# The order of maxima and scores in layer 3, and the place where layer 1 takes up the next heads' weights

## The diff under test

For layer 3 the second half of the maxima of each pair of steps is put ahead of the pair's second score, so that over two pairs the order score, maxima, score, maxima becomes maxima, score, score, maxima. For layer 1 the item `arrive` comes 18 steps into the group and no longer 12, eight steps after the fetch; the key and value products of the next group follow it.

```diff
@@ class Attention
     EAGER = False
     APART = False
+    MIRRORED = False
+    ARRIVE = 12
...
-            if ahead and x >= start + 12:
+            if ahead and x >= start + self.ARRIVE:
...
                 items += one + ps[:half] + carried + turns + eager(ys[:-1]) + [("values", x), ("values", x + 1)]
-                items += mid + eager(ys[-1:]) + two + ps[half:]
+                items += mid + eager(ys[-1:]) + (ps[half:] + two if self.MIRRORED else two + ps[half:])
...
 class NormedAttention(WideAttention):
-    EAGER = True
+    EAGER = MIRRORED = True
...
@@ class LatentAttention(SummedAttention)
+    ARRIVE = 18
     LEAD, NW = 4, 8
```

## What the kernel has to compute

```python
# layer 1: 8 heads of 32, 2048 queries and keys, no mask
q = x @ Wq.T;  c = x @ Wkv_down.T;  k = c @ Wk_up.T;  v = c @ Wv_up.T
out = softmax(q @ k.T * 32 ** -0.5) @ v @ Wo.T
# layer 3: 16 heads of 64; -999 on the last key for the first query
q = ln(x) @ Wq + bq;  k = ln(x) @ Wk + bk;  v = ln(x) @ Wv + bv
p = softmax(q @ k.T / sqrt(128) + mask)
h = (p @ v) @ Wo + bo + x
```

## Baseline

| | |
|---|---|
| median of 3 runs | 5134.28 us (5130.05 to 5134.71) |
| profiled execution, its own time | 5135.65 us |
| span of the profile | 5134.3 us |
| mean granted clock | 0.944 |
| TensorE busy | 4538.7 us, 88% |
| VectorE busy | 3153.6 us, 61% |
| ScalarE busy | 2497.0 us, 49% |
| GpSimd busy | 2307.4 us, 45% |
| layer 3, 3800 to 5000 us: TensorE busy in each 200 us | 196.44 to 199.27 us, clock 1.00 |
| layer 1, 1700 to 2200 us: TensorE / GpSimd busy in each 100 us | 76.59 to 84.84 / 68.56 to 92.97 us |

### One profiled run, no edit

One profiled execution on the slowest core, in us unless ns is written; L12 is line 12 of the kernel. 1 busy time (PEld: TensorE's weight loads), 2 busy tenths in 40 slices (PEclk: granted clock), 3 DMA queues, 4 the chain that ended last, 5 costly groups with the idle time before them and its releaser, 6 DMA issues. The chain is left out here.

```text
span 5134.3 us, 68804 instructions
## 1 busy us (share of the span) xinstructions
PE 4538.7 (88%) x27376; PEld 2216.5 (43%) x27376; DVE 3153.6 (61%) x4182; ACT 2497.0 (49%) x3814; POOL 2307.4 (45%) x1317
## 2 busy tenths in 40 slices
PE   5999999987887778869799999978799999999997
PEld 3444444445654333424322322224455555555554
DVE  4656565636765777762477777842465655566564
ACT  2344444446664555643266666641244444444443
POOL 0455555558762587880100000000166666666674
PEclk8999999988997899989799999988799999999998
DMA  1000000001110000000000000000000000000000
GB/s 33 3 3 3 3 3 3 3 27 35 32 32 12 2 2 2 1 24 1 3 2 2 1 2 1 1 9 1 12 1 3 3 1 3 3 3 1 3 1 9
DMA packets 61954, 36.81 MB, mean 7 GB/s; under 512 B 36308, under 2 KB 53888, under 8 KB 61376
## 3 DMA queue, kind: packets, MB, share of 16 engines
q1 hardware_dynamic: 61632, 32.41, 2.5%
HBM read 22.03 MB, written 1.05 MB: 4 GB/s over the span
## 5 line engine op out<-in xcount | busy, mean ns | idle before, releaser
L795 DVE TENSOR_REDUCE L_part<-banks 128x2 f32<-128x1024 f32 (+2 forms) x1600 | 1881.3, 1189 | 965.7 <-PE banks L646 826.7
L780 ACT ACTIVATE L_weights<-banks 128x1024 f32<-128x1024 f32 (+1 forms) x1600 | 1580.1, 1000 | 1058.9 <-PE banks L678 818.1
L704 PE MATMUL banks<-L_weights,L_V 128*32 128x512 f32 (+3 forms) x6400 | 1489.2, 602 | 2.7 <-ACT L_raw L729 1.8
L1002 POOL TENSOR_TENSOR L_wsum<-L_wsum,L_weights 128x1024 f32<-128x1024 f32 (+3 forms) x436 | 965.5, 2214 | 54.3 <-ACT L_weights L780 2.5
L985 POOL TENSOR_TENSOR L_wsum<-L_wsum,L_two 128x1024 f32<-128x1024 f32 x246 | 589.6, 2397 | 846.0 <-DVE L_two L969 842.7
L704 PEld LDWEIGHTS banks<-L_weights,L_V 128*64 128x64 f32 (+1 forms) x6400 | 282.6, 123 | 450.7 <-issue 396.0
L678 PE MATMUL banks<-L_QH,L_KH 64*128 64x512 f32 (+3 forms) x1664 | 432.1, 453 | 18.1 <-issue 8.7
L2523 POOL MEMSET F_xr<- 128x16 f32 x1 | 0.1, 126 | 933.5 <-POOLq L97 933.5
L646 PE MATMUL banks<-L_KH,L_QH 64*128 64x512 f32 (+3 forms) x1664 | 371.4, 428 | 31.4 <-ACT L_weights L780 17.4
L678 PE MATMUL banks<-L_QL,L_KH 64*128 64x512 f32 (+3 forms) x1664 | 372.0, 382 | 0.0
L678 PE MATMUL banks<-L_QM,L_onesrow 64*128 64x512 f32 (+3 forms) x1664 | 371.4, 380 | 0.0
(11 more groups left out here) (447 smaller groups left out, 5913.6 us busy)
## 6 DMA issues: line engine op xcount, KB each, us to landing
F_early<-F_V SPq DMA_DIRECT2D x63, 128.0 KB, 2.3
F_tab<-xpos SPq DMA_DIRECT2D x8, 512.0 KB, 4.2
F_h<-L_ffn_h_w SPq DMA_DIRECT2D x2, 1024.0 KB, 8.5
F_wqkv<-L_ffn_wqkv SPq DMA_DIRECT2D x2, 768.0 KB
L_cos<-rope_cos SPq DMA_DIRECT2D x1, 1024.0 KB, 4.7
L_sin<-rope_sin SPq DMA_DIRECT2D x1, 1024.0 KB, 6.7
out<-X SPq DMA_DIRECT2D x1, 1024.0 KB, 5.1
F_z<-F_x SPq DMA_DIRECT2D x32, 31.8 KB
```

The lines of the kernel that those rows point to most:

```text
L704: mm = pe.e.matmul(O[r, c:BANK], self.V[g % 2][:, kt, h, :], self.W[x % self.NW][:, y, c:BANK], start=kt < starts, stop=kt >= tiles - starts)
L780: act.e.activation(self.W[x % self.NW][:, :, c:BANK], self.banks(it)[:, :, c:BANK], ACT.Exp, scale=self.scale).then_inc(self.exped, 1)
L795: dve.e.tensor_reduce(self.part[n % 3][:, pr, j, p, :], self.banks(it)[:, :, 0:wide], AX.X, ALU.max).then_inc(self.mx_read, 1)
L1002: pool.e.tensor_tensor(acc[:, :, c:BANK], acc[:, :, c:BANK], W[:, :, c:BANK], ALU.add).then_inc(self.summed, 1)
```

## Forecast, written ahead of the run

TensorE was taken to bound layer 3, so a change there counts only where TensorE waits. The sum was 5134.3 - 16 (layer 3) - 12 (layer 1) = 5106 us, range 5070 to 5130.

## Measured

New time over old: 0.9951, so close to no change.

The changed kernel takes 5108.01 us (median of 5 runs, 5106.56 to 5115.49) against 5134.28 us before: a ratio of 0.9951, 95% interval 0.994 to 0.9962, so 0.5% faster. The forecast was 5106 us.

The account below looks back on a forecast made before the run.

Parts of the forecast that it names:

- The old wait: Layer 3: second maxima stand until the first score's exponential is read out; 0.21 us, 201 times in 1,300 us, about 44 us.
- The new wait behind a query or key product: Layer 3: VectorE makes the product's low part before reducing; about 0.65 us, 0.45 us more than before, about 40 pairs, 18 us lost.
- The sum of layer 3: Layer 3: some 34 us won in 160 pairs against 18 us lost in about 40, giving about 16 us.
- the gain in the other pairs: Layer 3: the other 160 pairs, without a query or key product last, usually wait for nothing and win some 34 us.
- The strongest way to the other side: Layer 3: 0.65 us also in 128 pairs adding two weight tiles, 83 us more, about 5189 us; slower by over 0.2%: 0.11.
- Layer 1, 12 us forecast: Layer 1: three more half-tile pairs, 3.7 us each, cover a 5.9 us wait for the next heads' weights; 12 us given back.
- the third wait: Layer 1: besides two TensorE stops for weights, 11.7 us in all, a third arrival probably costs about the same.
- run dry in the stop: Layer 1: GpSimd, busy 70 to 83%, runs out of work while TensorE stands, so little is made up later.

## Review

### Why the prediction was right, and where a term was off

The forecast was 5106 us, with about 16 us from layer 3 and 12 us from layer 1. The measured time is 5108.01 us against 5134.28 us (ratio 0.9951, 0.994 to 0.9962). The attention computes half tiles two at a time, as a pair, and the maxima for a later chunk in two lots beside them. The main cause of the gain is that in layer 3 the second lot, the second maxima, no longer waits for ScalarE to read the first score's banks (an ordinary pair of half tiles got 0.23 us shorter): with the new order in layer 3 alone the kernel took 5117.36 us against 5138.18 us on the same chip, and that layer's attention 1355.1 us from first to last score, against 1375.3 us before and 1355.5 us with the whole change. The rest is layer 1's: its weights are taken up later, the two waits of 11.7 us for them are gone, and its attention took 576.8 us in place of 585.6 us.

- **The old wait, 0.21 us a pair.** The distance from the last score term to the value product was read as 0.79 us with the wait and 0.58 us without. After, an ordinary pair shows 0.57 us (4378.64 to 4379.21). Right for such a pair. It mattered that the profile's "0.40 us idle" of the weight loads was not taken for the loss: over 201 waits that would have been 85 us, twice what was there to win.
- **The new wait behind a query or key product, 0.65 us in about 40 pairs.** Read ahead from three durations: the product, VectorE's low part, VectorE's reduction. The trace after shows 1.25 us from score term to value product in such a pair, 0.46 us more than the 0.79 us of before, where 0.45 us was forecast. The pairs are 44. With the old order kept in those 44 alone the kernel took 5085.58 us (ratio 0.99, 0.9886 to 0.9915), and layer 3's attention 1335.7 us in place of 1355.5 us: 19.8 us given away, forecast 18 us.
- **The sum of layer 3, 16 us forecast, 19.8 us measured.** The term that was too small is the gain in the other pairs: 34 us forecast, as 160 pairs at 0.21 us, against 39.4 us in 155 pairs, 0.25 us each. An ordinary pair gains 0.23 us from one value product to the next, 4.61 us before (upper two lines) and 4.38 us after (lower two):

```profile
4409.60 1.94 PE L704 MATMUL banks<-L_weights,L_V 128*64 128x512 f32 x8
...
4414.21 1.94 PE L704 MATMUL banks<-L_weights,L_V 128*64 128x512 f32 x8
```

```profile
4379.21 1.94 PE L706 MATMUL banks<-L_weights,L_V 128*64 128x512 f32 x8
...
4383.59 1.94 PE L706 MATMUL banks<-L_weights,L_V 128*64 128x512 f32 x8
```

Thirty pairs with two maxima and a part of the output projection ("join") of an earlier chunk gain 0.35 us each. In one of them the distance from score term (4424.10) to value product (4424.99) was 0.89 us before. The forecast priced every pair by the ordinary one.
- **The strongest way to the other side**, that the new wait would also fall in pairs in which VectorE adds two weight tiles, did not happen. In such a pair the add ends at 4381.80, the maxima's reduction runs from 4381.72 to 4382.93, and the second maxima start at 4383.23 with no idle time before them. Outside the 44 pairs none got longer by more than 0.12 us.
- **Layer 1, 12 us forecast, 8.8 us in the trace.** The step that failed is the third wait, which was thought probable: the profile before has two, of 5.8 and 5.9 us, and none at the first arrival. Of three waits, 17.6 us, the forecast gave back 12 us, 68%; 8.8 us of the 11.7 us that there were are 75%, so this share was about right. Its reason was only half right. GpSimd was to run dry in the stop; it did so behind it. The timeline before, around the first stop of TensorE (1865.9 to 1871.7):

```profile
1863.72 5.69 POOL L1002 TENSOR_TENSOR L_wsum<-L_wsum,L_weights 128x1024 f32<-128x1024 f32 x2
...
1869.38 1.26 POOL L932 TENSOR_TENSOR SACC<-SACC,L_divided 128x512 f32<-128x512 f32 x1
...
1870.60 2.35 POOL L985 TENSOR_TENSOR L_wsum<-L_wsum,L_two 128x1024 f32<-128x1024 f32 x1
...
1871.75 0.79 PE L678 MATMUL banks<-L_QA,L_KA 64*128 64x512 f32 x2 [5.82 <-DMA L_Wv<-L_attn_Wv_up]
...
1873.09 4.92 POOL L1002 TENSOR_TENSOR L_wsum<-L_wsum,L_weights 128x1024 f32<-128x1024 f32 x2
...
1873.32 1.93 PE L704 MATMUL banks<-L_weights,L_V 128*32 128x512 f32 x8
...
1880.51 2.36 POOL L985 TENSOR_TENSOR L_wsum<-L_wsum,L_two 128x1024 f32<-128x1024 f32 x1 [2.50 <-DVE L_two L969]
```

GpSimd works through the stop and then stands for 2.50 us; in the changed kernel the same add (at 1875.99) follows without a wait. That the part of a stop that cost nothing was absorbed by work in hand is likely and not shown.
- **Other numbers of layer 1.** Its attention was said to take 470 us, 3.7 us for each of 128 pairs; the trace before has 585.6 us from first to last score, 4.6 us a pair. GpSimd's share was given as 70 to 83%; in the five stretches of 100 us it was 69 to 93%. Neither changes the forecast: three more pairs cover a wait of 5.9 us either way.

That a wait costs time in layer 1 was shown by moving it alone: with the products in their new places and TensorE waiting right at the fetch, layer 1's attention took 594.5 us against 580.1 us of the changed kernel on the same chip, and the kernel 5124.5 us against 5111.81 us. With layer 1's part alone it took 5130.97 us against 5138.18 us (ratio 0.9986, 0.9977 to 0.9996). How the 8.8 us divide between the wait and the new place of the key, value and query products stays open: with the old wait and the new places the kernel took 5116.47 us, against 5117.36 us without layer 1's part, and layer 1 took 581.5 us, about half way.

The total came out within 2 us by luck: layer 3 was 4 us better and layer 1 some 3 us worse than forecast.

### What to carry to other kernels

Measure a wait by the distance between two fixed points of the pipeline with and without it, not by the idle time that is printed in front of an instruction: here 0.21 us against 0.40 us. Then measure it in each kind of step: it was 0.20 to 0.37 us. When a wait is moved from one engine to another, list what that other engine has to do first in every kind of step; the few steps in which it has more to do (44 of 256 pairs) gave back half of what the rest had won, and leaving the old order in them was worth as much again as the whole change to layer 3. A stop of TensorE can cost less than its length: in layer 1, where TensorE is busy 77 to 85% of the time, waits of 18.5 us cost 12.7 us.

### What the runs showed of the hardware

After a stop of 5.8 us TensorE comes back at half its clock. The profile before, in stretches (us; busy time with count of TensorE, its weight loads, VectorE, ScalarE and GpSimd; granted clock, DMA share, GB/s); the stop ends at 1871.7:

```profile
1871.70:1876.60 4.90, 4.85 (x20) 2.19 (x22) 1.22 (x1) 1.17 (x2) 4.61 (x3) 0.50 0.00 0
1876.60:1882.00 5.40, 4.79 (x30) 2.07 (x26) 4.79 (x5) 4.33 (x6) 2.90 (x2) 0.97 0.01 3
```

In the first 4.9 us the granted clock is 0.50, that is 1.2 GHz, and the value products of one half tile pair take 1.93 us (at 1873.32) in place of 1.07 us (at 1877.96). Behind the second stop, from 2027 to 2030 us, it is 0.50 as well. In the changed kernel the stretches around the same place are at 1.00:

```profile
1863.00:1868.00 5.00, 3.86 (x26) 1.67 (x26) 4.58 (x4) 3.64 (x5) 4.86 (x4) 1.00 0.14 25
1868.00:1873.00 5.00, 4.57 (x34) 1.66 (x32) 4.83 (x5) 2.23 (x3) 4.86 (x2) 1.00 0.03 7
```

The Trainium skill, in "TensorE: Matmul & The Clock Gate", Part 1, says that a gate lets through half or all of the clock's pulses and that half is the idle state. The 0.50 right behind the stop agrees.

The clock in layer 1 is also not the same from one execution to the next where nothing waits for weights: with layer 1's part alone the stretch 1850 to 1900 us was at 0.89 and 1950 to 2000 us at 0.93, in the changed kernel at 0.97 and 1.00, and the attention took 585.0 us against 576.8 us. A difference of a few us in this layer is not to be read from one profile. In layer 3, where TensorE hardly stops, its attention took 1355.0, 1355.1 and 1355.5 us in three executions of the new order, but 1356.9 and 1359.0 us in the two others, those with the early wait in layer 1. There nearly the whole difference lies at one and two places, each behind an idle time of 1.45 us ahead of a score, such as this one:

```profile
4596.29 0.50 PE L684 MATMUL banks<-L_QH,L_KH 64*128 64x512 f32 x2 [1.45 <-issue]
...
4598.23 3.58 PE L710 MATMUL banks<-L_weights,L_V 128*64 128x512 f32 x8
```

Eight value products take 3.58 us in place of 1.94 us, and the granted clock from 4600 to 4604 us is 0.80. At the same place of the program the changed kernel has the same idle time (1.46 us ahead of 4586.99) and 1.94 us.
